# Kept transposes, own transposes, attention order and the by-row seed: one edit of a macaron layer on eight cores

## The chip, the cores and the metric

One Trainium2 chip, eight cores, each with TensorE (PE), VectorE (DVE), ScalarE (ACT), GpSimd (POOL) and SyncE (SP). The metric is the device time in microseconds of the slowest core. All times below are microseconds unless marked ns; times inside a run count from the start of the span.

## The reference, cut to what matters

Two sequences of 1024 tokens, 128 wide; four experts with 512 hidden units, two of them chosen per token.

```python
x = x + 0.5 * ffn(layernorm(x))
x = x + attention(layernorm(x), W)
x = x + 0.5 * ffn(layernorm(x))

def ffn(x):
    topk_vals, topk_idx = top_k(x @ wr + br, 2)
    gates = softmax(topk_vals)
    y = gelu(x @ w1[e] + b1[e]) @ w2[e] + b2[e]          # every expert e
    c = gelu(b1[e]) @ w2[e] + b2[e];  c_sum = c.sum(experts)
    return sum over the two chosen of gates * (y - c[chosen] + c_sum)

def attention(x, W):
    probs = softmax(x @ x.T / sqrt(128))
    vac = where(probs < 0.01, probs, 0).sum(-1)
    sparse = where(probs < 0.01, 0, probs);  sparse /= sparse.sum(-1) + 1e-9
    return sparse @ x + 0.01 * (vac broadcast) @ W.T
```

## The kernel before, in words

Four cores share a sequence. Each core computes the first FFN for all 1024 tokens of its sequence, since attention needs all of them as keys, and attention and the second FFN for its own 256 tokens (two tiles of 128, t = 0 and 1, also the two query tiles q). Tokens lie on partitions for norms and residuals, and are transposed by PE (a product with an identity) for the layers. Every engine has an order written out by hand; semaphores carry what crosses engines. `sp`, `pe`, `act`, `pool`, `dve` are the five programs.

**Units and shares.** The work of both FFNs is a list of 48 units (32 of the first FFN) of one or two hidden tiles by 512 or 256 tokens. `up(u)` (L386 to L392) is the first layer: three products on rounded parts (hi*hi, lo*hi, hi*lo) into one of four banks `h_ps`; ACT's `gelu(u)` writes it; `down(u)` is the second layer into one of three banks `y_ps`. PE runs `up(u + 3)` ahead of `down(u)`. Where a unit is direct, GELU gives `h_full` and plain float32 products follow; otherwise ACT writes a rounded `h_hi` and the whole, and DVE's `split(u)` the rest (L975). Shares gather units: shares 0 to 6 are computed with features on partitions, `gate` (L989) multiplies them by gates broadcast through DRAM, `back` (L510) transposes the sums and `residual` (L1004) adds them. Shares 7 and 8 (units 28 to 31, tokens 512 to 767 and 768 to 1023 of expert 3) and 9 to 12 (the own FFN, one per expert) go by rows: `rows_down` (L426) has tokens on partitions, and `residual_by_rows` (L1026) multiplies by a gate per row and adds to X in one instruction. The constant `c_sum - c` per expert (`y_shift`) enters a by-row share through `shift_rows` (L418): PE transposes the broadcast column into the bank as a seed, one instruction per tile. A float32 product of 128 columns is two PE instructions.

**Opening.** SP loads x0, x1, then weights; ACT's queue loads the first half of w1 of expert 0, b1, the second half, the constants. `norm_stats`, `norm_var` (DVE: statistics, aggregation, an operation that adds epsilon), `rstd` (POOL's power, L814), `normalise` (DVE, L870), `x_T` (PE, L478), `x_hi` (ACT, L641) and `x_lo` (DVE, L879) make the first-layer input of one part; parts 0 and 1 are two tiles each, part 2 is four. `w1_first_hi/lo` split the halves of w1. On DVE the third part is normalised ahead of `router_rank(0)` and `router_choice(0)`; POOL's `w2_split_lo` (L801) starts after that choice. On PE `x_T(2)` is issued at u = 3 ahead of `up(6)`; unit 8 is the first with part 2.

**Attention.** Keys come in parts 0 (tiles 0 to 3), 1 (4 and 5) and END (6 and 7). `normed_T` (L534) transposes a normalised part, `aT_copy` (ACT) copies it, `scores(c, q)` (L542), `exp(c, q)` (ACT, L715, with its sum), `threshold(q)` (DVE, L1064), `keep(q, i)` (DVE, L1071: the mask by pieces, three pieces for q = 0 and two for q = 1), `kept_T` (PE, L549), `keptT_copy` (ACT), `attend` (PE, L559), `attention_sums` (DVE, seven kinds of small operations for both q, L1077 to L1090), `attention_vacuum` (L1095), `attention_out` (L1101). Then `own_norm_start` and `normalise` for each own tile, `x_T` (parts 3 and 4) and `own_ups` (L406), the first products of the own FFN. The order of scores is part 0 for both q, then for each q parts 1 and END.

Of the kernel before, what the change touches and what calls it, by code (L numbers as in the profile page):

```python
# [7 lines left out]
ALU = mybir.AluOpType  # L8
# [16 lines left out]
BLOCKS = [("x0", 256), ("w1_first0", 256), ("x1", 256), ("b1", 16), ("w1_first1", 256), ("w1_1", 512), ("w2_0", 512),  # L25
# [9 lines left out]
def build(nc, data, out):  # L35
# [87 lines left out]
    with ExitStack() as ctx:  # L123
# [15 lines left out]
        w1_raw, w1_hi, w1_lo = sb("w1_raw", [P, E, H]), sb("w1_hi", [P, E, H], F32R), sb("w1_lo", [P, E, H], F32R)  # L139
# [4 lines left out]
        b1_col = sb("b1_col", [P, K])  # L144
# [4 lines left out]
        neg_half = sb("neg_half", [P, NT])  # L149
        before = sb("before", [P, E, E])  # L150
        c_exp, c_sum, y_shift = sb("c_exp", [P, E]), sb("c_sum", [P, 1]), sb("y_shift", [P, E])
# [10 lines left out]
        class Norm:  # L162

            def __init__(self, kind):
                self.stats = sb(f"{kind}_stats", [P, NT, 6])
                self.mean_var = sb(f"{kind}_mean_var", [P, NT, 2])
                self.var_eps = sb(f"{kind}_var_eps", [P, NT])
# [3 lines left out]
                self.eps_done = sem(f"{kind}_eps_done")  # L171
# [34 lines left out]
        b1_in, consts_in = sem("b1_in"), sem("consts_in")  # L206
# [3 lines left out]
            sem(n) for n in ("zeroed", "ident_done", "before_done", "ones_done", "warm_zero"))  # L210
        wr_zero, wr_hi_done, wr_done = sem("wr_zero"), sem("wr_hi_done"), sem("wr_done")
# [6 lines left out]
            sem(n) for n in ("xT_ps", "own_xT_done", "xT_hi_done", "xT_lo_done", "logit_ps"))  # L218
        router, tanh_done = sem("router"), sem("tanh_done")
# [9 lines left out]
        keptT_ps, keptT_done, att_ps_done, att_small, att_vac, att_out = (  # L229
            sem(n) for n in ("keptT_ps", "keptT_done", "att_ps_done", "att_small", "att_vac", "att_out"))  # L230
# [39 lines left out]
        assert END_UNITS == [FFN1_UNITS - 2, FFN1_UNITS - 1]  # L270
# [3 lines left out]
        def part_of(part, transposed):  # L274

            first, n = X_PARTS[part]
            return transposed[:, first * P:(first + n) * P]

# [25 lines left out]
        SCORE_ORDER = [(0, q) for q in range(OT)] + [(c, q) for q in range(OT) for c in range(1, NPART)]  # L304

        def scored(c, q):

            return SCORE_ORDER.index((c, q)) + 1

# [18 lines left out]
        def _(sp):  # L328
# [5 lines left out]
            def load_w1(e):  # L334
                sp.dma_start(w1_raw[:, e, :], block_of(f"w1_{e}")).then_inc(w1_in[e], 16)
# [29 lines left out]
        def _(pe):  # L365
# [70 lines left out]
            def down(u):  # L436
# [3 lines left out]
                if by_rows(share):  # L440
                    if first:
                        shift_rows(share)
# [827 lines left out]
```

## Time and profile before

| what | value |
|---|---|
| median of 3 runs (lowest, highest) | 93.92 (93.47, 95.16) |
| the profiled execution's own time | 93.13 |
| its span on the slowest core (core 2) | 91.3 |
| spans of the eight cores | 90.3 to 91.3 |
| PE, DVE, ACT, POOL busy on core 2 | 85.1, 62.7, 57.3, 20.8 |
| granted clock of PE in all 40 slices | 9 or more tenths of full speed |

1.8 of the profiled time lie outside the span. Rows of a timeline are: start, time from the first start to the last end, engine, line, operation, what it writes and reads, count, and in brackets the idle time ahead of it with what ended it. "PEld" is PE's load of weights, "ACTq" and "SPq" the issue of DMAs. The ends of PE's products are modelled, so successive starts say more than ends.

### The profile page before, as it was taken

The numbers are of one execution on the slowest core, as the hardware profiler recorded it, in microseconds if no ns is written. First come the engines' busy times: TensorE is split into PE (matmuls) and PEld (weight loads), VectorE is DVE, ScalarE is ACT, GpSimd is POOL, SyncE is SP. The second block draws the span as 40 slices with busy tenths as digits, with TensorE's granted clock in tenths as the row PEclk, the third lists the DMA queues.
The fourth block names the chain that finished last, engine by engine and source line by source line (L and its number), as shares of the span: only waits on it lengthen the run. The fifth ranks groups of instructions, "written<-read, shape, count | busy, mean of one in ns | idle before, by whom it ended". The sixth has DMA issues, their size and how long they took to land.

```text
span 91.3 us, 1545 instructions; the slowest of 8 cores (90.3 to 91.3 us)
## 1 busy us (share of the span) xinstructions
PE 85.1 (93%) x497; PEld 71.3 (78%) x497; DVE 62.7 (69%) x210; ACT 57.3 (63%) x123; POOL 20.8 (23%) x33
## 2 busy tenths in 40 slices
PE   3999999979999999999999999997979989999990
PEld 3756898846868888888888999972649969999980
DVE  2185549987979997979987979879299662620141
ACT  0614998655789668687696747527765776974300
POOL 5033370560000096655050004044000220000000
PEclk9999999999999999999999999999999999999999
DMA  1989930000920003910000000000000000000001
GB/s 40 210 186 297 304 143 4 0 11 18 344 104 0 0 11 111 305 43 0 0 0 7 0 0 0 0 0 4 0 0 7 0 0 0 0 0 7 0 0 57
DMA packets 2863, 5.05 MB, mean 55 GB/s; under 512 B 680, under 2 KB 1576, under 8 KB 2600
## 3 DMA queue, kind: packets, MB, share of 16 engines
q1 hardware_dynamic: 2136, 4.56, 16.2%
q10 hardware_dynamic: 720, 0.41, 1.9%
q8 instruction: 4, 0.07, 0.3%
q14 instruction: 3, 0.02, 0.1%
HBM read 4.80 MB, written 0.16 MB: 54 GB/s over the span
## 4 chain that ended last, share of the span: by engine, by line
PE 79%; DMA 7%; DVE 6%; issue 2%; ACT 1%; ACTq 1%; DVEq 0%
PE y_ps L426 10%; PE h_ps L389 9%; PE h_ps L392 9%; PE h_ps L386 9%; DMA w_raw<-data 7%; PE y_ps L465 6%; PE y_ps L462 6%; PE y_ps L467 6%; PE y_ps L466 6%; PE h_ps L406 3%; PE y_ps L559 2%; PE prep_ps L559 2%; PE h_ps L549 2%; DVE X L1026 2%; DVE att_stats L855 1%
## 5 line engine op out<-in xcount | busy, mean ns | idle before, releaser
L975 DVE TENSOR_TENSOR h_lo<-h_ps,h_hi 128x512 fp32r<-128x512 f32 x22 | 15.1, 686 | 3.1 <-ACT h_ps L664 2.8
L660 ACT ACTIVATE h_hi<-h_ps,b_col 128x512 fp32r<-128x512 f32 x17 | 11.7, 689 | 7.3 <-PE h_ps L392 6.6
L664 ACT ACTIVATE h_full<-h_ps,b_col 128x256 f32<-128x256 f32 (+1 forms) x28 | 12.2, 496 | 5.2 <-PE h_ps L392 5.2
L386 PE MATMUL h_ps<-xT_hi,w_hi 128*128 128x512 f32 (+1 forms) x40 | 15.4, 385 | 0.0
L664 ACT ACTIVATE h_ps<-h_ps,b_col 128x512 f32<-128x512 f32 x22 | 14.4, 656 | 0.8 <-PE h_ps L392 0.8
L389 PE MATMUL h_ps<-xT_hi,w_lo 128*128 128x512 f32 (+1 forms) x40 | 14.0, 350 | 0.1
L392 PE MATMUL h_ps<-xT_lo,w_hi 128*128 128x512 f32 (+1 forms) x40 | 14.1, 352 | 0.0
L426 PE MATMUL y_ps<-w_raw,h_full 128*128 128x128 f32 x88 | 11.3, 275 | 0.0
L426 PEld LDWEIGHTS y_ps<-w_raw,h_full 128*128 128x128 f32 x88 | 10.5, 191 | 0.0
L465 PE MATMUL y_ps<-h_hi,w_lo 128*128 128x512 f32 x22 | 8.9, 407 | 0.6 <-issue 0.6
L386 PEld LDWEIGHTS h_ps<-xT_hi,w_hi 128*128 128x128 f32 x40 | 7.5, 188 | 2.1 <-issue 0.5
L389 PEld LDWEIGHTS h_ps<-xT_hi,w_lo 128*128 128x128 f32 x40 | 7.5, 188 | 1.8 <-issue 0.5
L467 PE MATMUL y_ps<-h_hi,w_hi 128*128 128x512 f32 x22 | 8.7, 394 | 0.0
L466 PE MATMUL y_ps<-h_lo,w_hi 128*128 128x512 f32 x22 | 8.7, 393 | 0.0
L392 PEld LDWEIGHTS h_ps<-xT_lo,w_hi 128*128 128x128 f32 x40 | 7.5, 188 | 1.2 <-DVE xT_lo L879 0.2
L1026 DVE SCALAR_TENSOR_TENSOR X<-y_ps,row_gates,X 128x128 f32<-128x128 f32 x11 | 3.5, 347 | 7.2 <-PE y_ps L426 7.1
L796 POOL TENSOR_TENSOR w_lo<-w_raw,w_hi 128x512 fp32r<-128x512 f32 x3 | 3.9, 1297 | 16.1 <-DVE y_sum L989 12.3
L814 POOL TENSOR_TENSOR ffn_rstd<-ffn_var_eps,neg_half 128x2 f32<-128x2 f32 (+2 forms) x5 | 3.6, 724 | 15.1 <-DVE ffn_var_eps L864 15.1
L566 PE MATMUL h_ps<-warm 128*128 128x512 f32 x13 | 5.6, 601 | 1.5 <-DVE warm L1110 1.5
L462 PE MATMUL y_ps<-h_full,w_raw 128*128 128x256 f32 (+1 forms) x20 | 6.1, 421 | 0.0
L814 POOL TENSOR_TENSOR att_rstd<-att_var_eps,neg_half 128x1 f32<-128x1 f32 (+2 forms) x4 | 3.0, 750 | 13.6 <-DVE att_var_eps L864 13.6
L801 POOL TENSOR_TENSOR w_lo<-w_raw,w_hi 128x512 fp32r<-128x512 f32 x4 | 5.1, 1295 | 3.8 <-DVE tanh_in L941 3.5
(151 smaller groups left out, 163.2 us busy)
## 6 DMA issues: line engine op xcount, KB each, us to landing
gate_all<-gate_dram SPq DMA_DIRECT2D x2, 1024.0 KB, 6.1
w_raw<-data SPq DMA_DIRECT2D x7, 256.0 KB, 7.8
X<-data SPq DMA_DIRECT2D x2, 128.0 KB, 3.5
w_raw<-data ACTq DMA_DIRECT2D x2, 128.0 KB, 5.3
X<-data SPq DMA_DIRECT2D x1, 256.0 KB, 8.6
const_in<-data ACTq DMA_DIRECT2D x1, 70.0 KB, 7.7
y<-X ACTq DMA_DIRECT2D x1, 64.0 KB, 1.6
y<-X SPq DMA_DIRECT2D x1, 64.0 KB, 1.6
```

What stands on the lines that cost most here:

```text
L386: mm(ps, hi, hi_x, start=True, stop=False)
L389: mm(ps, lo, hi_x, start=False, stop=False)
L392: last = mm(ps, hi, lo_x, start=False, stop=True)
L426: last = mm(rows_ps(share, t), h_full[:, u % NBUF, i * n + t * P:i * n + (t + 1) * P], w2_raw[:, k, :], start=False, stop=(k % HT == HT - ...
L462: last = mm(ps, w2_raw[:, k, :], h_full[:, b, cols], start=start, stop=stop)
L465: mm(ps, w2_lo[:, k, :], hi, start=start, stop=False)
L466: mm(ps, w2_hi[:, k, :], lo, start=False, stop=False)
L467: last = mm(ps, w2_hi[:, k, :], hi, start=False, stop=stop)
L660: nc.scalar.activation(h_hi[:, b, cols], h_ps[:, b, cols], ACT.Gelu, bias=b1_col[:, k:k + 1])
L664: last = nc.scalar.activation(full[:, b, cols], h_ps[:, b, cols], ACT.Gelu, bias=b1_col[:, k:k + 1])
L814: gp.tensor_tensor(norm.rstd[:, t], norm.var_eps[:, t], neg_half[:, t], ALU.pow).then_inc(norm.rstd_done, 1)
L975: ve.tensor_tensor(h_lo[:, b, :], h_ps[:, b, :], h_hi[:, b, :], ALU.subtract).then_inc(h_lo_done, 1)
```

## The change

- **Loads.** b1 has no DMA of its own: its 16 columns follow the second half of w1 of expert 0 in one block of 272 columns.
- **Epsilon.** The statistics get a third group of count 0 with sum of squares epsilon * 128, set once; `norm_var` has no second operation, and POOL's power reads the variance.
- **Opening order.** ACT rounds the second w1 half ahead of `x_hi(0)`, and DVE takes its remainder ahead of `x_lo(0)`. DVE ranks and chooses for chunk 0 ahead of normalising part 2; POOL's second-layer split waits for that normalisation. PE issues `x_T(2)` after `up(6)`.
- **Shift.** `shift_rows` is gone. PE transposes the four columns once at u = 12 (`shift_broadcast`), ACT copies the bank to `shift_all`, and DVE adds gate times shift to X, four times in units 18 to 22 and eight times after the own router (`add_shift`). The first product of a by-row share starts its bank.
- **End of the first FFN.** Unit 29's first tile, `back(BASE)`, its second tile; DVE runs `residual` ahead of `residual_by_rows(7)`.
- **Attention opening.** Part 1 is normalised on ACT (`normalise_part1`, Identity with scale and bias from `shift_of_norm`); scores of part 1 for both q ahead of END's transposes; exp in a new order, with the first kept copy ahead of the last exp.
- **Attention end.** `kept_T(1, 1)` ahead of `attend(0, 2)`; `x_T` of the first own tile ahead of the last product of `attend(1, 1)`; the sums are taken per q, those of q = 1 behind `own_norm_start(0)`.
- **Waits.** `gelu` and `split` lose a wait on `h_used`, `residual_by_rows` loses up to three.

```diff
-BLOCKS = [("x0", 256), ("w1_first0", 256), ("x1", 256), ("b1", 16), ("w1_first1", 256), ("w1_1", 512), ("w2_0", 512),
+BLOCKS = [("x0", 256), ("w1_first0", 256), ("x1", 256), ("w1_first1_b1", 272), ("w1_1", 512), ("w2_0", 512),
...
+        SCORE_ORDER = [(c, q) for c in range(NPART) for q in range(OT)]
+        EXP_ORDER = [(0, 0), (0, 1), (1, 0), (END, 0), (1, 1), (END, 1)]
...
+            def shift_broadcast():
+                pe.wait_ge(c_step, 3)
+                for e in range(E):
+                    last = mm(prep_ps[:, e * P:(e + 1) * P], y_shift[:, e:e + 1].to_broadcast([P, P]), ident[:],
+                              start=True, stop=True, is_transpose=True)
+                last.then_inc(shift_ps, 1)
...
             for u in range(END_UNITS[0]):
-                if u == 3:
-                    x_T(OWN_PART - 1)
                 if u + LAG < FFN1_UNITS:
                     up(u + LAG)
+                if u == 3:
+                    x_T(OWN_PART - 1)
...
+                if u == 12:
+                    shift_broadcast()
...
-                down(u)
+                if u < BACK_UNIT:
+                    down(u)
+            pe.wait_ge(h_gelu, BACK_UNIT + 1)
+            rows_down(BACK_UNIT, range(OT - 1))
             back(BACK_BASE, 1)
-            shift_rows(LAST_ROW_SHARE)
+            rows_down(BACK_UNIT, range(OT - 1, OT))
+            rows_bank_free(LAST_ROW_SHARE)
...
             W_row_sums()
+            for q in range(OT):
+                scores(1, q)
             normed_T(END)
-            for c, q in SCORE_ORDER[OT:]:
-                scores(c, q)
+            for q in range(OT):
+                scores(END, q)
...
             kept_T(1, 0)
+            kept_T(1, 1)
             attend(0, 2)
-            kept_T(1, 1)
             attend(1, 0)
-            attend(1, 1)
-
+            attend(1, 1, (N // 2, N - P))
             x_T(OWN_PART)
+            attend(1, 1, (N - P, N))
...
             w1_first_hi(0)
+            w1_first_hi(1)
             x_hi(0)
-            w1_first_hi(1)
             x_hi(1)
-            act.wait_ge(b1_in, 16)
...
+            def normalise_part1():
+                act.wait_ge(nmr_done, 1)
+                first, n = PARTS[1]
+                for t in range(first, first + n):
+                    nc.scalar.activation(aN[:, t, :], X[:, t, :], ACT.Identity, bias=neg_mean_rstd[:, t - first:t - first + 1],
+                                         scale=att_norm.rstd[:, t:t + 1]).then_inc(part1_done, 1)
...
             aT_copy(0)
+            normalise_part1()
+            exp(0, 0)
             aT_copy(1)
+            exp(0, 1)
             aT_copy(END)
+            exp(1, 0)
+            exp(END, 0)
+            exp(1, 1)
+            keptT_copy(0, 0)
+            exp(END, 1)
...
-            pool.wait_ge(router, router_ops(1) - 1)
+            pool.wait_ge(ffn_norm.y_done, NT)
...
-                ve.tensor_scalar(norm.var_eps[:, tiles], norm.mean_var[:, tiles, 1], LN_EPS, None,
-                                 ALU.add).then_inc(norm.eps_done, 1)
...
+            def add_shift(e, tile, row, count):
+                if count == 1:
+                    dve.wait_ge(shift_done, 1)
+                wait(dve, shift_added, count - (OT if tile < OT else NT))
+                xt = X[:, tile, :]
+                ve.scalar_tensor_tensor(out=xt, in0=shift_all[:, e, :], scalar=row_gates[:, row, e:e + 1], in1=xt,
+                                        op0=ALU.mult, op1=ALU.add).then_inc(shift_added, 1)
...
+            def full_sum(q):
+                one = slice(q, q + 1)
+                ve.tensor_tensor(Z[:, one], Z_part[:, q, END:END + 1], Z_early[:, one], ALU.add).then_inc(att_small[q], 1)
+                dve.wait_ge(att_small[q], 1)
+                ve.reciprocal(inv_Z[:, one], Z[:, one]).then_inc(att_small[q], 1)
...
-            normalise(ffn_norm, ffn_normed, 3, *X_PARTS[2])
             router_rank(0)
             router_choice(0)
+            normalise(ffn_norm, ffn_normed, 3, *X_PARTS[2])
...
+            threshold(0)
+            keep(0, 0)
+            keep(0, 1)
+            early_sum(1)
+            keep(0, 2)
+            threshold(1)
+            full_sum(0)
+            keep(1, 0)
+            keep(1, 1)
+            kept_sums(0)
+            attention_vacuum(0)
             attention_out(0)
             own_norm_start(0)
+            full_sum(1)
+            kept_sums(1)
+            attention_vacuum(1)
             normalise(ffn_norm, ffn_normed, OWN_PART + 1, 0, 1)
...
+            for e in range(E):
+                for t in range(OT):
+                    add_shift(e, t, t, GT + OT * e + t + 1)
```

`kept_sums(q)` is what `attention_sums` was but for the two operations of `full_sum(q)`, for one q.

## Rows read from the trace of the kernel before

**Rows 1.** The chain that ended last, by engine (page, part 4).
```profile
PE 79%; DMA 7%; DVE 6%; issue 2%; ACT 1%; ACTq 1%; DVEq 0%
```
**Rows 2.** The same chain in order of time, core 2: start, duration, what.
```profile
1.67 6.77 DMA w_raw<-data
```
**Rows 3.** Who waited for whom, core 2: total, times, longest.
```profile
ACT h_hi L660 <- PE h_ps L392: 6.6, 10, 1.5
...
DVE h_lo L975 <- ACT h_ps L664: 2.8, 6, 0.7
...
PEld h_ps L389 <- DVE w_lo L885: 0.3, 1, 0.3
...
PEld h_ps L386 <- ACT w_hi L641: 0.2, 1, 0.2
```
**Rows 4.** Timeline of DVE in the opening, core 2.
```profile
5.39 0.48 DVE L855 BATCH_NORM_STATS2 ffn_stats<-X 128x6 f32<-128x128 f32 x2
...
6.09 0.60 DVE L870 TENSOR_SCALAR ffn_normed<-X,ffn_mean_var,ffn_rstd 128x128 f32<-128x128 f32 x2 [0.22 <-POOL ffn_rstd L814]
```
**Rows 5.** DMA issues of x0 and x1, core 2: count, size, time to landing.
```profile
X<-data SPq DMA_DIRECT2D x2, 128.0 KB, 3.5
```
**Rows 6.** Timeline around the transposes of part 2, core 2.
```profile
16.32 0.60 PE L478 MATMUL prep_ps<-ident,ffn_normed 128*128 128x128 f32 x4
...
19.54 0.68 DVE L879 TENSOR_TENSOR xT_lo<-prep_ps,xT_hi 128x512 fp32r<-128x512 f32 x1
...
19.75 0.47 PE L465 MATMUL y_ps<-h_hi,w_lo 128*128 128x512 f32 x1 [0.56 <-issue]
...
20.98 0.39 PE L392 MATMUL h_ps<-xT_lo,w_hi 128*128 128x512 f32 x1
```
**Rows 7.** Timeline from the end of the first FFN to the first scores, core 2.
```profile
55.74 0.38 PE L418 MATMUL y_ps<-ident,y_shift 128*128 128x128 f32 x2
...
55.96 1.95 PE L426 MATMUL y_ps<-w_raw,h_full 128*128 128x128 f32 x16
...
56.65 1.11 DVE L870 TENSOR_SCALAR aN<-X,att_mean_var,att_rstd 128x128 f32<-128x128 f32 x4
56.80 1.28 ACT L645 ACT_TABLE_LOAD   x1
...
60.62 1.94 PE L542 MATMUL h_ps<-aT 128*128 128x512 f32 x4
...
61.64 0.35 DVE L1026 SCALAR_TENSOR_TENSOR X<-h_ps,row_gates,X 128x128 f32<-128x128 f32 x1 [0.39 <-issue]
```
**Rows 8.** Timeline of DVE at the first own residual, core 2.
```profile
80.88 0.61 DVE L1026 SCALAR_TENSOR_TENSOR X<-y_ps,row_gates,X 128x128 f32<-128x128 f32 x2 [1.03 <-PE y_ps L426]
```
**Rows 9.** Timeline of the last scores and the first threshold, core 2.
```profile
63.66 0.38 ACT L641 ACTIVATE aT<-y_ps 128x256 f32<-128x256 f32 x1 [0.37 <-PE y_ps L534]
...
64.76 0.70 PE L542 MATMUL y_ps<-aT 128*128 128x256 f32 x2
...
66.08 0.21 DVE L1064 TENSOR_SCALAR Z_thresh<-Z_part,Z_early 128x1 f32<-128x1 f32 x1 [0.59 <-ACT expS L715]
```
**Rows 10.** Timeline of the kept scores and the first own tile, core 2.
```profile
67.35 0.86 ACT L641 ACTIVATE keptT<-h_ps 128x256 f32<-128x256 f32 x2 [0.51 <-PE h_ps L549]
...
68.68 0.74 DVE L1071 SCALAR_TENSOR_TENSOR kept<-expS,Z_thresh 128x512 f32<-128x512 f32 x1
...
69.36 0.15 DVE L1077 TENSOR_TENSOR Z<-Z_part,Z_early 128x2 f32<-128x2 f32 x1
...
70.40 0.61 DVE L1095 SCALAR_TENSOR_TENSOR X<-w_sum_all,vac_share,X 128x128 f32<-128x128 f32 x2
...
70.93 0.34 DVE L1101 SCALAR_TENSOR_TENSOR X<-y_ps,inv_den,X 128x128 f32<-128x128 f32 x1
...
72.66 0.34 DVE L870 TENSOR_SCALAR ffn_normed<-X,ffn_mean_var,ffn_rstd 128x128 f32<-128x128 f32 x1 [0.65 <-POOL ffn_rstd L814]
...
73.76 1.60 PE L406 MATMUL h_ps<-own_xT,w_raw 128*128 128x128 f32 x12 [0.37 <-ACT own_xT L641]
```

More of the change, by code:

```diff
@@ L426, in rows_down @@
                         last = mm(rows_ps(share, t), h_full[:, u % NBUF, i * n + t * P:i * n + (t + 1) * P], w2_raw[:, k, :],
-                                  start=False,
+                                  start=(k % HT == 0 and (t == 0 or share in (LAST_ROW_SHARE, LAST_SHARE))),
                                   stop=(k % HT == HT - 1 and (t == n // P - 1 or share in (LAST_ROW_SHARE, LAST_SHARE))))
@@ L441, in down @@
                     if first:
-                        shift_rows(share)
+                        rows_bank_free(share)
                     pe.wait_ge(h_gelu, u + 1)
@@ L532, in normed_T @@
                 for t in range(n):
-                    pe.wait_ge(att_norm.y_done, first + t + 1)
+                    if c == 1:
+                        pe.wait_ge(part1_done, t + 1)
+                    else:
+                        pe.wait_ge(att_norm.y_done, first + t + 1 - (OT if c == END else 0))
                     last = transpose(aT_ps_of(c)[:, t * P:(t + 1) * P], aN[:, first + t, :], ident[:])
@@ L550, in kept_T, with attend @@
                 last.then_inc(keptT_ps, 1)
-            def attend(q, i):
+            def attend(q, i, keys_of=None):
                 pe.wait_ge(keptT_done, piece_count(q, i))
-                first, end = PIECES[q][i]
+                first, end = keys_of or PIECES[q][i]
                 if i == 0:
@@ L854, in norm_stats, with norm_var @@
                 for t in range(first, first + n):
[L855 to L857 removed]
+                    ve.bn_stats(norm.stats[:, t, 0:6], X[:, t, :]).then_inc(norm.stats_done, 1)
+            def norm_var(norm, first, n, tiles_before):
                 for i in range(n):
@@ L861, in norm_var @@
                 last.then_inc(norm.var_done, 1)
-                dve.wait_ge(norm.var_done, part)
-                tiles = slice(first, first + n)
-                ve.tensor_scalar(norm.var_eps[:, tiles], norm.mean_var[:, tiles, 1], LN_EPS, None,
-                                 ALU.add).then_inc(norm.eps_done, 1)
             def normalise(norm, dst, part, first, n):
@@ L871, in normalise, with shift_of_norm @@
                                      ALU.subtract, ALU.mult).then_inc(norm.y_done, 1)
+            def shift_of_norm():
+                dve.wait_ge(att_norm.rstd_done, 2)
+                first, n = PARTS[1]
+                ve.scalar_tensor_tensor(out=neg_mean_rstd[:], in0=att_norm.mean_var[:, first:first + n, 0], scalar=-1.0,
+                                        in1=att_norm.rstd[:, first:first + n], op0=ALU.mult, op1=ALU.mult).then_inc(nmr_done, 1)
             def x_lo(part):
@@ new lines, in kept_sums @@
+            def kept_sums(q):
+                one = slice(q, q + 1)
+                dve.wait_ge(kept_done, piece_count(q, len(PIECES[q]) - 1))
+                ve.tensor_reduce(kept_sum[:, one], kept_part[:, q, 0:len(PIECES[q])], AX.X, ALU.add).then_inc(att_small[q], 1)
+                dve.wait_ge(att_small[q], 3)
+                ve.tensor_tensor(vac[:, one], Z[:, one], kept_sum[:, one], ALU.subtract).then_inc(att_small[q], 1)
+                ve.scalar_tensor_tensor(out=den[:, one], in0=Z[:, one], scalar=SUM_EPS, in1=kept_sum[:, one],
+                                        op0=ALU.mult, op1=ALU.add).then_inc(att_small[q], 1)
+                dve.wait_ge(att_small[q], 4)
+                ve.tensor_tensor(vac_share[:, one], vac[:, one], inv_Z[:, one], ALU.mult).then_inc(att_small[q], 1)
+                dve.wait_ge(att_small[q], 5)
+                ve.reciprocal(inv_den[:, one], den[:, one]).then_inc(att_small[q], 1)
@@ L1192, in _ @@
                 norm_stats(att_norm, tile, 1)
-                norm_var(att_norm, c + 1, tile, 1, tile)
-            for c in range(1, len(ATT_NORMS)):
+                if t == 0:
+                    shift_of_norm()
+                norm_var(att_norm, tile, 1, tile)
+            for c in range(2, len(ATT_NORMS)):
                 normalise(att_norm, aN, c + 1, *ATT_NORMS[c])
```

181 lines of the change are left out of this document (83 added, 98 removed).

## The prediction

> **What bounds the kernel now.** First the chain that ended last: 79% of the span is TensorE (PE), and besides it only the DMA of the opening stands out [rows 1]. That DMA is the second half of w1 of expert 0: issued at 1.67, landed at 8.44 [rows 2]. Then the waits: PE waits for ACT's rounding of that half (0.2) and DVE's remainder of it (0.3), while in the middle ACT and DVE wait for others, not PE for them [rows 3]. So the stages differ: the opening is bound by a transfer, the first FFN by PE, the attention by a chain through POOL, DVE, ACT and PE, the own FFN at the end by PE again. A PE instruction saved or added counts in full in the first FFN and in the own FFN; in the attention only what stands on the chain counts.
>
> **The opening.** Four edits. (a) The epsilon operation between variance and POOL's power is gone, as a third group in the statistics carries it. DVE's first normalisation starts at 6.09 behind POOL; without that step it starts when DVE is free, 5.39 + 0.48 = 5.87: 0.21 earlier [rows 4]. The third group makes each aggregation read 9 numbers instead of 6; three numbers more are taken as nothing. The four extra small memsets run while DVE waits for x0. (b) b1's own DMA is gone and its columns ride behind w1's second half, which moves up one place in ACT's queue, beside x1. PE's two waits for it, 0.2 + 0.3, go [rows 3]; next late is the remainder of x1's transpose, which the third product of unit 2 needs: I take 0.15 back for it. (c) The half now loads beside x1, so x1 can come later. x1 landed 3.5 after its issue at about 1.2, so near 4.7 [rows 5], 0.7 before DVE asks for it at 5.39 [rows 4]. 128 KB more beside it costs from nothing to 1.15 (the half shared the queues with 256 KB of w1 of expert 1 from 4.7 to 8.44, some 0.1 MB per us); beyond the slack that is 0 to 0.46. I take 0.2, as x0's and x1's quick landings lie nearer. So PE is ahead by 0.21 + 0.5 - 0.15 - 0.2 = 0.36, between 0 and 0.56.
>
> The rule that speaks against (b) is in the Trainium skill, "DMA: Bandwidth & Descriptors", section "How a descriptor splits into AXI transactions": a row that doesn't start on a 256-byte boundary costs an extra, partly used transaction. The new rows are 1088 bytes long, so most start off it; by that the half would land some tens of per cent later, an estimate that eats part of the slack of (c). No run here shows it yet.
>
> (d) The first router goes ahead of the third normalisation on DVE, POOL's second-layer split waits for the normalisation instead of the router, and PE transposes part 2 after unit 6's first product instead of before it. The PE wait of 0.56 at 19.75 [rows 6] is for that split and mostly goes. But the late transpose takes its place: from the transposes at 16.32 to the end of x_lo at 19.54 + 0.68 = 20.22 is 3.90, through ACT's copy, ACT's two GELUs of unit 6 and DVE's subtraction, all in that order. The transposes now start one unit of first products (0.70, three of 0.23) later, at 17.02 less the lead; x_lo ends at 20.92 less the lead; unit 8's third product, which ran at 20.98 [rows 6], needs it. So of the 0.56 nothing stays and the gain is the lead, 0.36. The slowest of eight cores counts; the cores lie 1.0 apart, and a core that x1 binds gains less. I take -0.3 for the opening, between -0.8 and +0.3.
>
> **The shift.** Twelve 0.11 transposes that seeded the by-row shares (two each ahead of shares 7 to 12) go. The price of 0.11 is the step from 55.74 to 55.96 for two [rows 7]. Added are four on PE at unit 12, +0.44 on the path; one ACT copy of 512 columns, 0.6, hidden by ACT's 6.6 of waiting for PE; four DVE additions of 0.35 in units 18 to 22, hidden by DVE's own waits, 2.8 in all [rows 3], and by a lead of two units; without that cover they would cost 1.4. Eight more additions come after the last router, 8 x 0.30 = 2.4: the first own residual, which DVE began at 80.88 after 1.03 of idling [rows 8], is then some 1.4 late, but PE needs a bank again only two shares later, some 4 us on. Nothing.
>
> **The attention opening.** All in the clock of before, with PE's last first-layer product at the same moment. Without the seed, unit 28 starts at 55.74 instead of 55.96; the second transposition back stands in the middle of unit 29, and the eight products of share 8's second tile end at 60.18, 0.44 earlier [rows 7]. On DVE the residual follows the normalisation, which ends at 56.65 + 1.11 = 57.76; part 1's statistics move by only 0.15. Without the epsilon steps and with fewer waits ahead of its instructions (0.39 of sequencer time before 61.64 [rows 7]) the last tile is updated near 61.1 instead of 61.64 and normalised by about 63.0. ACT's two new normalisations of part 1 end near 61.55; PE isn't there before 61.97: 60.18 and four 512-wide products, 1.8. So both are hidden. Identity on ACT isn't shown in the trace; a normalisation costs 0.3 to 0.4 there.
>
> Then PE's order decides: two transposes of part 1 at 61.97; copy some 0.5 later, 62.51 to 62.89 (before, 63.66 to 64.04 [rows 9]); scores (1,0) and (1,1) start 0.1 later, at 62.98, and take 0.54 + 0.43, to 63.95; only then come the last tiles' transposes, though these tiles were ready at 63.0. Their copy ends at 64.81, the END scores start at 64.86 (before, 64.76), the threshold follows 1.32 later as before: 66.18 against 66.08 [rows 9]. So about 0.9 of earlier statistics is lost behind two score products, and the stage ends 0.1 later. Bounds: -0.8 if PE takes the transposes in time, +0.4.
>
> **Kept scores and own start.** Let T be the first threshold, 66.08. ACT's first copy of kept transposes starts at T + 1.27 [rows 10], and the last exp is now queued behind it: copy to T + 1.65, exp and its sum to T + 2.06, second threshold T + 2.17 instead of T + 1.14. DVE has the third mask done by T + 1.89 and idles 0.28; threshold and two dependent sums then take 0.44. The last mask, T + 2.60 to T + 3.34 before [rows 10], ends at T + 4.02. PE has its transposes ahead of the end of the first product: four of 0.11, then eight instructions of that product, and 0.26 of hand-overs: DVE's attention_out(0) starts at T + 5.6, before at 70.93 = T + 4.85. From there to the normalised own tile was 1.73, of which DVE idled 0.65 for POOL [rows 10]. Without epsilon DVE is free 0.87 after the start; but now the second query's sums stand ahead of the normalisation: 1.04 for the same sort of chain (69.36 to 70.40) and 0.31 for its vacuum term [rows 10]. Start + 2.22, where POOL alone would allow 1.52. The transposes of own rows, put ahead of the last product, hold PE for this, and the second query's result with it. The own first layer follows 1.10 after the normalisation (72.66 to 73.76): T + 8.92, before T + 7.68: +1.24. Bounds: +0.2 if the q = 1 sums and the last exp hide, +1.7.
>
> Behind it PE is bound as before; the shares 10 to 12 lose six instructions: -0.66; share 9's two lie beside waits.
>
> **Sum**: -0.30 + 0.44 + 0.10 + 1.24 - 0.66 = +0.82. The profiled execution took 93.13, so 93.95. That execution lies 0.79 under the median of the three runs shown and 0.34 under the fastest of them; I add 0.35 for it: 94.3.
>
> **Rivals.** (1) *The attention tail hides.* If DVE's small sums run beside POOL's power and the second mask isn't late, the own part starts 0.2 after its old distance to T instead of 1.24: 94.3 - 1.04 = 93.3; if also PE's order at the opening lets the early statistics through, 0.9 more, 92.4; with the opening at its best end 91.9, and with both epsilon steps of the own rows (0.21 each) 91.5. For it: before, the same kind of sums cost nothing because DVE was idle; against it: in the new order they stand behind attention_out(0), which has to wait for PE. (2) *Slower: the half lands late and ACT waits for it in order.* ACT now rounds the second half ahead of x0's transposed copy. If the half gains only its earlier issue, it lands near 8.0, the copy moves from 7.1 to 8.4 and the first product by 1.3, against 0.4 of gains elsewhere: +0.9 in place of -0.3, 95.5. It decides from a landing after some 6.4. For it: the half took 6.77 [rows 2]; against: x1, in whose place in the queues it now is, took 3.5 [rows 5]. (3) *Slower: Identity isn't in the table that exp uses.* Two loads of 1.28 [rows 7], one hidden before part 1's statistics are there and one on the way to the first exp, some +1.6: 95.9. Against it: Copy ran beside both tables without a load. The Trainium skill, "ScalarE: Activation LUTs", section "Table sets: the hidden batching unit", says that identity stands in every set as filler; by that this rival falls. No run here shows it yet. (4) *The change doesn't do what it says* at the own part: the seeds were hidden, so the 0.66 isn't won: 95.0. Against it: PE has no wait there.
>
> **Chances.** Forecast, a loss of about 1%: 0.56. Rival 1 0.26 (half of it at its full size). Rival 2 0.10, rival 3 0.03, rival 4 0.05. A measurement of this kernel tells about 2% from no change; against 93.13 + 0.35 the bounds are 91.6 and 95.4. Faster by over 2%: 0.13; within 2%: 0.66; slower by over 2%: 0.21, of it 0.08 from the forecast's own upper end, where the tail costs 1.7 and the opening gives nothing. Range 92.0 to 95.9.
>
> **What would show it.** Right: PE's wait at 9.39 is gone; a wait of some 0.5 ahead of unit 8's third product and none before the END transposes' tiles; the last exp behind the first kept copy; DVE busy with small sums between the first own power and its normalisation while PE idles over 1 us at the own transposes; DVE's eight additions without a PE wait. Wrong: ACT waiting for w1's second half with x0's transposes done; a third table load in the attention; PE without a wait between the products and the own first layer; or an attention whose first threshold comes clearly earlier, counted from the end of the first FFN.

## The result and the profile after

The changed kernel takes 95.5 us (median of six executions, 95.36 to 95.67) beside 93.7 for the kernel before (also the median of six), a ratio of 1.019 by the medians. The forecast was 94.3 with a range of 92.0 to 95.9: the time lies in the range, but the loss is about 2% where about 1% was forecast, and the forecast's sum has no term for what makes the difference. Ratios are taken over undisturbed executions (this one is then 1.023, interval 1.020 to 1.027), and executions in which two or more cores of a die had a mean clock of 0.97 or less, whatever the kernel, are left out below, which leaves none of the kernel before on the chip of `fill`, `pe_order`, `act_order` and `own_undone`.

In the chain that ended last, on the slowest core (core 1), the opening's DMA is gone (7% before [rows 1]) and PE has taken its place, with 6% of the span in products of zeros that stand ahead of the first transposes:
```profile
PE 87%; issue 4%; DVE 3%; ACT 2%; POOLq 1%; POOL 1%; DVEq 0%
```
The view of the cores shows what the prediction didn't look for. The granted clock is the share of PE's full speed that it was given. Before, all eight cores had a mean of 1.00 and spans of 90.3 to 91.3; after:
```profile
core 1: 93.8 us, clock 0.982
core 2: 91.8 us, clock 1.000
...
core 6: 93.6 us, clock 0.982
core 7: 91.1 us, clock 1.000
```
Four cores keep the clock, with spans of 91.1 to 91.9; the other four show 0.982 or so and 92.5 to 93.8. Which cores these are changes from execution to execution; in each of the six there was at least one, and the slowest core is the time. The windows of core 1 show where the mean comes from (columns: stretch, its length, busy time and instructions of PE, PE's weight loads, DVE, ACT and POOL, then PE's granted clock, DMA share, GB/s):
```profile
64.00:65.00 1.00, 0.53 (x5) 0.21 (x3) 0.00 (x0) 0.46 (x2) 0.00 (x0) 1.00 0.00 0
...
66.00:67.00 1.00, 0.11 (x1) 0.00 (x0) 0.67 (x4) 0.55 (x4) 0.00 (x0) 1.00 0.00 0
67.00:68.00 1.00, 0.84 (x4) 0.40 (x4) 1.00 (x6) 0.44 (x2) 0.00 (x0) 1.00 0.00 0
68.00:69.00 1.00, 0.54 (x5) 0.57 (x6) 0.73 (x6) 0.59 (x3) 0.00 (x0) 1.00 0.00 0
69.00:70.00 1.00, 1.00 (x8) 1.00 (x7) 1.00 (x3) 0.00 (x0) 0.00 (x0) 0.51 0.10 25
70.00:71.00 1.00, 1.00 (x6) 1.00 (x6) 0.94 (x8) 0.60 (x1) 0.00 (x0) 0.50 0.00 0
```
PE idles between the scores and the attention products, and then, just as its long run of transposes and products begins, works at 0.50, the lower of its two levels (1.2 of 2.4 GHz), until past 72: six to eight instructions per us where core 2 does eleven or twelve. Core 6 does much the same. On cores 0 and 4 the clock falls before that run, with the first kept transposes under way and one wait still ahead; core 0:
```profile
66.00:67.00 1.00, 0.74 (x4) 0.40 (x4) 1.00 (x6) 0.26 (x1) 0.00 (x0) 0.94 0.00 0
67.00:68.00 1.00, 0.57 (x3) 0.40 (x3) 0.73 (x5) 0.76 (x4) 0.00 (x0) 0.50 0.00 0
```

Core 2 keeps its clock and so shows the change itself. PE's timeline there (start, duration, group, in brackets the idle time before it):
```profile
62.72 1.13 PE L566 MATMUL h_ps<-aT 128*128 128x256 f32 x4 [0.25 <-ACT aT L674]
63.69 0.38 PE L556 MATMUL y_ps<-ident,aN 128*128 128x128 f32 x2
64.54 0.70 PE L566 MATMUL y_ps<-aT 128*128 128x256 f32 x2 [0.47 <-ACT aT L674]
...
66.66 0.84 PE L573 MATMUL h_ps<-ident,kept 128*128 128x128 f32 x4 [0.98 <-DVE kept L1132]
68.02 0.68 PE L583 MATMUL y_ps<-aN,keptT 128*128 128x128 f32 x4 [0.53 <-ACT expS L756]
...
73.98 0.33 PE L497 MATMUL y_ps<-ident,ffn_normed 128*128 128x128 f32 x1 [0.92 <-DVE ffn_normed L914]
74.14 0.39 PE L583 MATMUL prep_ps<-aN,keptT 128*128 128x128 f32 x2
74.67 1.60 PE L424 MATMUL h_ps<-own_xT,w_in_sb 128*128 128x128 f32 x12
76.64 0.33 PE L497 MATMUL y_ps<-ident,ffn_normed 128*128 128x128 f32 x1 [0.36 <-DVE ffn_normed L914]
```
and DVE's, beside [rows 9, 10]:
```profile
65.86 0.21 DVE L1125 TENSOR_SCALAR Z_thresh<-Z_part,Z_early 128x1 f32<-128x1 f32 x1 [0.81 <-ACT expS L756]
...
67.98 0.21 DVE L1125 TENSOR_SCALAR Z_thresh<-Z_part,Z_early 128x1 f32<-128x1 f32 x1 [0.24 <-ACT expS L756]
...
71.63 0.35 DVE L1167 SCALAR_TENSOR_TENSOR X<-y_ps,inv_den,X 128x128 f32<-128x128 f32 x1 [0.83 <-PE y_ps L583]
...
73.58 0.34 DVE L914 TENSOR_SCALAR ffn_normed<-X,ffn_mean_var,ffn_rstd 128x128 f32<-128x128 f32 x1
74.67 0.35 DVE L1167 SCALAR_TENSOR_TENSOR X<-prep_ps,inv_den,X 128x128 f32<-128x128 f32 x1 [0.74 <-PE prep_ps L583]
76.24 0.35 DVE L914 TENSOR_SCALAR ffn_normed<-X,ffn_mean_var,ffn_rstd 128x128 f32<-128x128 f32 x1 [0.49 <-POOL ffn_rstd L862]
```
The first threshold T is 65.86. The first attention output comes at T + 5.77 (before T + 4.85), the first own layer on PE at T + 8.81 (before T + 7.68): the sequence that was forecast, each step within 0.2. But look at the last product of the second query tile, at 74.14: it stands behind the own transposes, which wait 0.92 for DVE, so the second attention output (74.67) waits 0.74 for PE. The second tile is normalised at T + 10.38; before, at T + 8.83. That is 1.55 later, and the prediction followed only the first tile.

Inside a stage the cores agree to 0.02 us, so stages are compared more finely than times can be. The table is read from the timelines of all runs, on cores whose clock stayed: E is the end of PE's last first-layer product of the first FFN (median of the cores), T the first threshold, and from T to the first own layer, to the second own normalisation, and to the start of the last group of residuals. Each ratio is to the kernel before on the same chip.

| kernel | E | E to T | T to own layer | T to 2nd own norm. | T to last residual | time, us | ratio to before |
|---|---|---|---|---|---|---|---|
| before | 55.3 | 10.17 | 7.68 | 8.83 | 22.48 | 93.7 | |
| after, clock kept | 55.7 | 10.05 | 8.81 | 10.38 | 23.19 | | |
| after, core 1 | | 10.05 | 10.33 | 11.90 | 24.69 | 95.5 | 1.023 |
| fill | 55.6 | 10.05 | 8.82 | 10.38 | 23.19 | 94.1 | |
| pe_order | 55.7 | 10.05 | 8.31 | 9.12 | 22.14 | 94.4 | |
| act_order | 55.5 | 10.05 | 8.40 | 9.96 | 22.77 | 93.6 | |
| own_undone | 55.6 | 10.05 | 7.52 | 8.67 | 21.48 | 92.8 | |
| undone_fill | 56.0 | 10.05 | 7.71 | 8.86 | 21.67 | 92.6 | 0.989 (0.986 to 0.993) |
| no_shift | 55.2 | 10.49 | 7.71 | 8.86 | 22.53 | 93.5 | 1.000 (0.997 to 1.004) |
| no_opening, clock kept | 57.1 | 10.05 | 7.71 | 8.86 | 21.66 | 94.2 | 1.007 (1.003 to 1.011) |
| no_opening2 | 55.7 | 10.05 | 7.70 | 8.86 | 21.66 | 92.7 | 0.997 (0.994 to 1.000) |
| end_first | 55.6 | 9.16 | 7.72 | 8.88 | 21.67 | 91.6 | 0.984 (0.980 to 0.989) |
| fill_xT | 56.0 | 10.05 | 8.82 | 9.54 | 22.65 | 93.6 | 1.004 (1.000 to 1.007) |
| no_attopen | 55.8 | 9.02 | 7.72 | 8.87 | 21.67 | 91.5 | 0.982 (0.978 to 0.986) |
| before_gap, clock kept | 55.2 | 10.17 | 8.68 | 9.73 | 23.36 | | |
| before_gap, core 0 | | 10.18 | 10.08 | 11.26 | 24.90 | 94.9 | 1.015 (1.011 to 1.018) |

On cores that keep the clock the change costs 0.4 at E, gives 0.12 back to T, and costs 0.71 behind T: 1.0 us. On cores 1 and 6, whose clock fell at the start of the dense run, 24.69 - 23.19 = 1.50 come on top, all behind T; on cores 0 and 4 it is 1.1, as PE waits in part of the time at the lower clock. The time grows by less than the two together, as the cores lie 1 apart anyway and the one that falls need not be the one that would have been last.

### The profile page after: what moved, and what is told of

Read it like the earlier page. It is cut to its first block, busy times and chain, and to the rows that moved or that the text cites. A ratio compares the mean times of both kernels' runs of the same rounds, so it can differ in the third digit from the quotient of the medians.

```text
span 93.8 us, 1487 instructions; the slowest of 8 cores (91.1 to 93.8 us)
## 1 busy us (share of the span) xinstructions
PE 86.0 (92%) x489; PEld 72.6 (77%) x489; DVE 64.7 (69%) x222; ACT 58.1 (62%) x126; POOL 20.6 (22%) x33
## 4 chain that ended last, share of the span: by engine, by line
PE 87%; issue 4%; DVE 3%; ACT 2%; POOLq 1%; POOL 1%; DVEq 0%
PE y_ps L445 10%; PE h_ps L410 10%; PE h_ps L404 9%; PE h_ps L407 9%; PE h_ps L590 6%; PE y_ps L484 6%; PE y_ps L481 6%; PE y_ps L486 5%; PE y_ps L485 5%; PE h_ps L566 3%; PE y_ps L583 3%; PE h_ps L573 2%; PE h_ps L424 2%; PE prep_ps L510 1%; PE h_ps L445 1%
## 5 line engine op out<-in xcount | busy, mean ns | idle before, releaser
L693 ACT ACTIVATE h_hi<-h_ps,w_in_sb 128x512 fp32r<-128x512 f32 x17 | 11.7, 690 | 7.1 <-PE h_ps L410 7.0
L697 ACT ACTIVATE h_ps<-h_ps,w_in_sb 128x512 f32<-128x512 f32 x22 | 14.5, 658 | 0.8 <-PE h_ps L410 0.8
L697 ACT ACTIVATE h_full<-h_ps,w_in_sb 128x256 f32<-128x256 f32 (+1 forms) x28 | 12.2, 491 | 4.4 <-PE h_ps L410 4.4
L844 POOL TENSOR_TENSOR w_lo<-w_in_sb,w_hi 128x512 fp32r<-128x512 f32 x3 | 3.9, 1286 | 17.9 <-DVE y_sum L1039 12.5
L862 POOL TENSOR_TENSOR ffn_rstd<-ffn_mean_var,neg_half 128x2 f32<-128x2 f32 (+2 forms) x5 | 3.7, 732 | 18.5 <-DVE ffn_mean_var L908 18.5
L590 PE MATMUL h_ps<-warm 128*128 128x512 f32 x13 | 6.2, 649 | 1.5 <-DVE warm L1176 1.5
L590 PEld LDWEIGHTS h_ps<-warm 128*128 128x128 f32 x13 | 4.0, 327 | 2.3 <-DVE warm L1176 1.5
L849 POOL TENSOR_TENSOR w_lo<-w_raw,w_hi 128x512 fp32r<-128x512 f32 x4 | 5.1, 1283 | 2.9 <-DVE ffn_normed L914 2.5
```

The source lines that it names most:

```text
L590: mm(h_ps[:, NBUF - 1, :], warm[:, 0:P], warm[:], start=True, stop=True)
L693: nc.scalar.activation(h_hi[:, b, cols], h_ps[:, b, cols], ACT.Gelu, bias=b1_col[:, k:k + 1])
L697: last = nc.scalar.activation(full[:, b, cols], h_ps[:, b, cols], ACT.Gelu, bias=b1_col[:, k:k + 1])
```

## The experiments

The theory: the forecast sum is about right for a core that keeps its clock, and the rest is PE's clock, which falls because PE idles longer between the scores and the attention products. The rival: the order of the tail costs all of it, and the clock is a sign beside it.

**fill**: the idle places filled with products that nobody reads.
```diff
             normed_T(END)
+            fill(0, 2)
             for q in range(OT):
                 scores(END, q)
+            fill(1, 4)
             kept_T(0, 0)
             kept_T(0, 1)
+            fill(1, 2)
             attend(0, 0)
```


> The changed kernel with eight 128x512 products of zeros in PE's idle places of the attention: two ahead of the END scores, four ahead of the first kept transposes, two ahead of the first attention product; nothing reads what they write. At 0.21 us each (512 columns at the pitch of the up products' 0.11 for 256) they fill idle time of 0.47, 0.98 and 0.53 us and delay nothing by more than 0.1. Theory A (the clock): the granted clock stays at 1.00 on every core, spans of 91.1 to 92.3, time 93.6 to 94.1. Rival B (the order of the tail costs the whole 1.8 us on the path, the clock is a sign beside it): 95.2 to 95.7. Rival C (the products get in the way of the kept transposes): above 95.7.

No core's mean clock is below 0.998 in any of its four executions, 93.87 to 94.30, 1.4 below the changed kernel (which was measured in another session). Every distance behind T is the changed kernel's to 0.01, so no order moved; PE is busy where it idled and the clock stays:
```profile
66.00:67.00 1.00, 1.00 (x5) 0.58 (x4) 0.57 (x2) 0.65 (x4) 0.00 (x0) 1.00 0.00 0
...
69.00:70.00 1.00, 1.00 (x12) 1.00 (x11) 1.00 (x3) 0.29 (x1) 0.00 (x0) 1.00 0.13 25
70.00:71.00 1.00, 1.00 (x11) 0.85 (x9) 0.94 (x8) 0.72 (x2) 0.00 (x0) 1.00 0.00 0
```
(core 3, the same columns). The rival falls: the order of the tail is untouched, and what the clock cost is gone.

**pe_order, act_order, own_undone**: parts of the tail put back.
```diff
 pe_order
             kept_T(1, 0)
-            kept_T(1, 1)
             attend(0, 2)
+            kept_T(1, 1)
             attend(1, 0)
-            attend(1, 1, (N // 2, N - P))
+            attend(1, 1)
             x_T(OWN_PART)
-            attend(1, 1, (N - P, N))
 act_order
-            keptT_copy(0, 0)
             exp(END, 1)
+            keptT_copy(0, 0)
```
own_undone has both, and DVE's masks and sums as before, the sums of both query tiles together.

> The changed kernel with PE's order of the kernel before behind the thresholds: the last kept transposes behind the third attention product of the first query tile, the own transposes behind the last attention product. If PE's order makes the first attention output late, it comes about 0.45 us earlier after the first threshold (5.8 to 5.3: four transposes of 0.11) and the own first layer 0.3 to 0.45 earlier on cores whose clock stays; the clock still falls on some cores under theory A, as the idle time ahead of the kept transposes stays: 95.0 to 95.3. If VectorE's sums make it late, no change: 95.3 to 95.7.

> The changed kernel with the last exponential ahead of the first kept copy on ScalarE. The first attention product waits for the copy (0.3 later) instead of the last exponential; PE's idle time of 0.53 us ahead of it becomes 0.2 to 0.3, and the second threshold comes 0.4 earlier. Theory A: the clock still falls on some cores, time 95.1 to 95.5, undisturbed cores 0.1 to 0.3 shorter. If that idle time alone lowers the clock, it stays at 1.00 on every core and the time is 93.4 to 93.9.

> The changed kernel with the whole order of the kernel before behind the scores (exponentials, masks, sums of both query tiles together, PE's order); opening, attention opening and shift stay changed. The own start comes 1.0 to 1.2 us earlier after the first threshold (7.7 for 8.8), so undisturbed cores have spans of 90.1 to 91.1. Theory A with the idle time ahead of the kept transposes as the cause of the lower clock: it still falls on some cores, 94.0 to 94.6. Rival B (the order behind the scores is all, and the clock goes with it): no core at the lower clock, 92.4 to 93.0.

pe_order was expected 0.45 shorter on cores with their clock and is 1.05 shorter behind T (22.14 for 23.19): the first attention output gains 0.5, the second 1.26. The clock falls as expected, on at least one core in every execution; the time, 94.4, is below the 95.0 to 95.3 expected. act_order gains 0.42 (expected 0.1 to 0.3), and the clock, expected to fall, stayed on all cores in three of four executions: with one wait gone the fall is rarer, in these few. own_undone gains 1.71, and two of four kept the clock; its 92.8 is the time expected of the rival, though the clock does fall in the other two. With 1.05 for PE's order and 0.42 for ScalarE's, 0.24 is left for DVE's masks and split sums and for what the parts do together; no run has that part alone.

**fill_xT**: of the two edits in PE's order, only the own transposes put back, on top of fill.
```diff
-            attend(1, 1, (N // 2, N - P))
-            x_T(OWN_PART)
-            attend(1, 1, (N - P, N))
+            attend(1, 1)
+            x_T(OWN_PART)
```


> fill with one edit: the own transposes behind the last attention product instead of inside the second one; the kept transposes stay ahead of the first product's end. If the own transposes hold the second attention output, it comes 0.7 to 0.8 us earlier after the first threshold (8.81 in fill), PE's 0.36 of waiting at the second own transposes goes, and the last residual comes 0.4 to 0.6 earlier after the threshold (23.19): spans of 91.2 to 91.5, clock 1.00 on every core, time 93.4 to 93.7. Rival (the kept transposes' place is the whole of the 1.06 that pe_order gained): 23.1 to 23.2 again, 94.0.

0.54 shorter behind T, with the first own layer at the same T + 8.82: all of it is the second tile's. PE's rows of core 2 show the products no longer cut and the second own transposes without their wait:
```profile
70.98 1.95 PE L583 MATMUL prep_ps<-aN,keptT 128*128 128x128 f32 x16
73.63 0.33 PE L497 MATMUL y_ps<-ident,ffn_normed 128*128 128x128 f32 x1 [0.70 <-DVE ffn_normed L921]
...
75.77 0.27 PE L497 MATMUL y_ps<-ident,ffn_normed 128*128 128x128 f32 x1
```
By subtraction the other 0.51 of pe_order is the place of the kept transposes; it is also what the first attention output gained there.

**before_gap**: the other way round, the kernel before with one order of the changed kernel, which makes PE wait for the last exponential. In the kernel before, PE waits ahead of the first kept transposes alone (core 2):
```profile
66.88 0.91 PE L549 MATMUL h_ps<-ident,kept 128*128 128x128 f32 x4 [0.55 <-DVE kept L1071]
67.79 0.71 PE L559 MATMUL y_ps<-aN,keptT 128*128 128x128 f32 x4
```
```diff
-            for c, q in SCORE_ORDER[OT:]:
+            for c, q in SCORE_ORDER[OT:-1]:
                 exp(c, q)
+            keptT_copy(0, 0)
+            exp(*SCORE_ORDER[-1])
...
```


> The kernel before with one order of the changed kernel: the first kept copy ahead of the last exponential on ScalarE, so that PE waits for that exponential ahead of its first attention product. Undisturbed cores 0.3 to 0.5 longer than the kernel before's. Theory A (PE's idle time between the scores and the attention products lets the clock fall): on some cores the clock falls to 0.50 near 67 to 72 us and these are 1.2 to 1.9 longer, the time 94.5 to 95.3 beside 93.5. Rival (something else of the change lowers the clock): 1.00 on every core, 93.8 to 94.1.

94.9, ratio 1.015 (1.011 to 1.018), and in five of six executions at least one core has a mean clock of 0.982 or less. Cores that keep it are 0.9 longer behind T (23.36 for 22.48), more than expected. On core 0, PE's rows and then one of its windows:
```profile
66.22 0.91 PE L549 MATMUL h_ps<-ident,kept 128*128 128x128 f32 x4 [0.55 <-DVE kept L1073]
67.58 0.68 PE L559 MATMUL y_ps<-aN,keptT 128*128 128x128 f32 x4 [0.46 <-ACT expS L715]
68.48 0.97 PE L549 MATMUL h_ps<-ident,kept 128*128 128x128 f32 x4 [0.21 <-DVE kept L1073]
```
```profile
69.00:70.00 1.00, 1.00 (x7) 1.00 (x6) 1.00 (x8) 0.52 (x1) 0.00 (x0) 0.50 0.00 0
```
Its first own layer comes at T + 10.08, on cores with their clock at T + 8.68: 1.40 for the clock, without any other edit of the change. In the kernel before, a core fell in 3 of 45 executions. So the added idle time is enough to bring the fall about; filling it, in the changed kernel, is enough to keep the clock. (The sixth execution, without a fall, took 94.89 as well: one core had a span of 93.1 at a clock of 0.999, so the fall isn't all that makes a core late.)

**undone_fill**: own_undone and fill together.

> The changed kernel with the order of the kernel before behind the scores (as in own_undone) and the eight idle-time products of fill. Theory A: the clock stays at 1.00 on every core, spans of 89.6 to 90.7 as the undisturbed cores of own_undone, time 92.2 to 92.6. Rival: the products cost 0.3 or more on the path (spans of 90 to 91.1, time 92.6 to 93.0), or the clock falls all the same on some core (93.0 to 93.5).

No core's mean clock is below 0.998 in six executions, as the theory had it: 92.64 (expected 92.2 to 92.6), 1.1% faster than the kernel before. The products aren't free here: T to the own layer grew by 0.19, as two of them stand ahead of an attention product that no longer waits. It is the base of the runs below.

**no_shift**: the seeds back on PE, no broadcast, no additions on DVE.

> undone_fill with the shift seeded on PE again, as in the kernel before: no broadcast into shift_all, no additions of it on VectorE, two seed transposes ahead of each share by rows. By the prediction's terms the shift's move brought 0.66 in the own shares and cost 0.44 for the broadcast, so 0.2 longer than undone_fill (spans of 89.8 to 90.9). Rival (the seeds were hidden in the own shares): 0.3 to 0.5 shorter. Rival (the broadcast is hidden on PE): 0.5 to 0.7 longer.

0.9 longer than undone_fill, beyond all three expectations. The stages say why: from unit 5's down product to E the broadcast costs 0.44 (35.33 for 34.89, on all cores), E to T gets 0.44 from four seeds, and T to the end 0.86 from eight. The eight additions on DVE show nowhere.

**no_opening, no_opening2**: the opening of before on undone_fill; the second also with GpSimd's split where it was.
```diff
 no_opening2, on GpSimd
-            pool.wait_ge(ffn_norm.y_done, NT)
+            pool.wait_ge(router, router_ops(1) - 1)
             w2_split_lo(0)
```


> undone_fill with the opening of the kernel before: b1 by a DMA of its own ahead of the second half of w1, the orders of ScalarE, VectorE and PE up to the third unit as before. If the opening's gain of 0.3 to 0.41 that the trace shows at units 4 to 8 reaches the end: 0.3 to 0.4 longer than undone_fill. If it is given back before the attention: no difference (within 0.1).

> no_opening with GpSimd's second-layer split behind the first router again, as in the kernel before (no_opening left it behind the third normalisation, and there VectorE's two comparisons of the router took 1.11 and 1.31 us beside it instead of 0.22). If these slow comparisons made no_opening's 1.2 us: comparisons at 0.22 again, unit 8's third product without its wait of 1.08, and against undone_fill only the opening's own 0.3 to 0.4: spans of 90.7 to 91.1, time 92.9 to 93.2. Rival (the opening's order itself is worth 1.2): 91.6 again.

no_opening's cores came out 1.2 longer (E at 57.1) where 0.3 to 0.4 was expected, for a reason of its own: GpSimd's split, released early, ran beside the router's comparisons (last section). no_opening2 mended it: comparisons at 0.23 and 0.22, E at 55.7. That is within 0.3 of undone_fill and of the changed kernel, so the opening's gain isn't found at E. The medians of all its cores lie 0.5 below those of the kernel before on its chip, undone_fill's 0.4; the ratios of the times say 0.7% in favour of the new opening. Whether it gains anything stays open between 0 and 0.7 us; the expected 0.3 to 0.4 isn't shown.

**no_attopen**: the attention opening of before (residuals, normalisation, scores, copies and exponentials in the old order) on undone_fill. **end_first**: only PE's order there.
```diff
 end_first
+            normed_T(END)
             for q in range(OT):
                 scores(1, q)
-            normed_T(END)
-            fill(0, 2)
             for q in range(OT):
                 scores(END, q)
```


> undone_fill with the attention opening of the kernel before: residuals, normalisation of part 1 on VectorE, scores, copies and exponentials in their old order; shift and own part as in undone_fill. From the end of the first FFN to the first threshold undone_fill takes 10.05; the kernel before took 10.17 with four seed transposes (0.44) in it. If the reordering costs, 9.6 to 9.8 and the time 0.2 to 0.5 shorter (spans of 90.0 to 90.3); if it gains, 10.2 to 10.5 and the time as much longer; if it only moves waits, 10.0 to 10.1.

> undone_fill with PE's transposes of the last two tiles ahead of the scores of part 1 (and without the two idle-time products there). The prediction said that the earlier statistics are lost behind two score products. If so, the END scores come 0.5 to 0.8 us earlier, counted from the end of the first FFN (8.74 in undone_fill), the first threshold with them (10.05), spans of 89.6 to 90.1, time 91.8 to 92.1. Rival (ScalarE's copies and exponentials, in order, set the END scores): 0 to 0.2 earlier, no difference in time.

Both beat every other version. no_attopen reaches T 1.03 earlier (expected at most 0.45) and takes 91.45; end_first gets 0.89 of it back (expected 0.5 to 0.8) by one move and takes 91.57. In end_first on core 2 the last transposes run ahead of the part-1 scores, and the END scores follow without a wait:
```profile
62.54 0.74 PE L556 MATMUL y_ps<-ident,aN 128*128 128x128 f32 x2
63.12 1.04 PE L566 MATMUL h_ps<-aT 128*128 128x256 f32 x4
63.99 0.59 PE L566 MATMUL y_ps<-aT 128*128 128x256 f32 x2
```

## Why the prediction came out as it did

**What it had no step for: the clock.** "All in the clock of before" stands ahead of the attention opening in the prediction. That is the assumption that failed, and none of the rivals was about it. The fall costs a core 1.1 to 1.5 us, and because the slowest of eight counts and the fall finds at least one in every execution, the whole program pays. That 95.5 still lies in the range is luck: the slow end of the range stood for a dearer tail and an opening without gain, not for this. Without the fall (fill) the changed kernel took 94.1 beside the forecast's 94.3, and this closeness is in part luck too, as the terms below miss both ways (+0.42 at E for +0.14, -0.12 for +0.10, +1.13 for +1.24, -0.42 for -0.66). A sign was there in the forecast itself: it had the exponential behind the kept copy, so PE waiting ahead of the first attention product; idle time was priced as lateness alone. The other wait comes from the attention opening: the part-1 scores no longer stand behind the END transposes, so that PE has run out of scores earlier and waits 0.98 ahead of the first kept transposes, before 0.55.

**Opening, -0.30.** The steps are seen: the half landed 4.3 us after its issue (core 1) instead of 6.77 [rows 2], PE's wait for it is gone, and PE's weight load for unit 8's third product waits 0.4 for the remainder of part 2, as forecast, though the product itself is only some 0.1 late. But the lead over the kernel before is 0.2 by the medians of the cores at unit 5's down product (20.38 for 20.60), and with the broadcast's 0.44 and 0.2 more that the products to E took in every changed version (34.89 for 34.69 even without the broadcast) E is 0.4 later. The 0.2 is not explained: it builds up evenly between 30 and 50, some 0.01 a unit with no wait, and no_opening2, which has the old opening, has it too. Forecast: 0.14 later.

**Broadcast, +0.44.** Measured 0.44.

**Attention opening, +0.10.** Measured -0.12, but not for the reasons given. no_attopen keeps the old order without seeds and epsilon steps and needs 9.02 where the kernel before needs 10.17: the edits left in it (no seeds, no epsilon steps, fewer waits) were worth 1.15 there, and the reordering costs 1.03. The prediction named the right place ("lost behind two score products", 0.9; end_first gets back 0.89), but took the loss only as a gain missed: it set the new order against the old one with its seeds, and so didn't see that the reordering itself is the loss.

**Own start, +1.24.** Measured +1.13 at the first own layer, and its parts behave as described: second threshold at T + 2.12 (forecast 2.17), first attention output at 5.77 (5.6), normalisation 1.95 behind it (2.22). The step that failed is which tile was followed. "The transposes of own rows, put ahead of the last product, hold PE for this, and the second query's result with it" was written and not priced: the second tile is 1.55 later, and it is the later tile that PE runs into, with its wait of 0.36 at 76.64. The second query's sums, which the prediction held for the main cost, can't be more than a small part: 0.24 of the 1.71 is left for all of DVE's edits.

**Own shares, -0.66.** The seeds were worth more, 0.86 with share 9's two, which were said to lie beside waits. In the changed kernel only 0.42 arrives (own layer to last residual 14.38 for 14.80), since the late second tile takes the rest. Rival 4 (seeds hidden) falls by no_shift.

**Rivals.** The second fell with the half's landing. The third fell with the table loads: three, as before, of 1.28 each, and none between exp's and GELU's. The rule that the prediction cited from the Trainium skill, "ScalarE: Activation LUTs", section "Table sets: the hidden batching unit", that identity is in every set, agrees with that. The other rule, "DMA: Bandwidth & Descriptors", section "How a descriptor splits into AXI transactions", can't be told from these runs: the half of 136 KB in unaligned rows took 4.3, the other half of 128 KB 3.1, beside other traffic. Rival 1 didn't happen in the changed kernel, but its 0.9 for statistics let through by PE's order is what end_first wins with one move.

## What to carry to other kernels

Where PE's work is chained to other engines, count its idle time over a stretch before and after an edit, not only what ends late: a wait that looks hidden can be paid in the clock of the dense work behind it, and the slowest core counts. When an instruction on an in-order engine is moved ahead to wait there, follow what stands behind it to its own end, here the second tile. And compare a reordering with the old order that has all the other edits too; here edits worth 1.15 hid one that costs 1.03.

## What the runs showed of the hardware

The granted clock fell to 0.50 for some 3 to 4 us in the middle of a kernel in which PE was busy nine tenths of the time. PE's named waits from the part-1 transposes to the third group of kept transposes add up to 0.25 + 0.47 + 0.98 + 0.53 = 2.23 us in the changed kernel and in pe_order (a core fell in every execution), 0.55 + 0.55 + 0.46 + 0.21 = 1.77 us in before_gap (in five of six), 0.25 + 0.47 + 0.98 = 1.70 in own_undone and act_order (in three of eight). Not all of this lies ahead of every fall: on cores 0 and 4 of the changed kernel and core 2 of pe_order the clock fell before the last wait, that for the exponential. In the kernel before it were 0.56 + 0.56, and in 3 of 45 executions (on two chips) one core had 0.982, at a place that no trace recorded. With the products of fill it was none of 57 executions of seven kernels; in the eighth, no_opening, whose PE waited 1.08 us more near 20, a core had 0.982 in four of twelve, again at a place not recorded. Which core falls is not settled by the order of the work, as all eight run the same.

DVE's two comparisons of the router took 1.11 and 1.31 us in no_opening, where they ran beside GpSimd's split, and 0.23 and 0.22 in no_opening2, where they didn't; in the former (core 3, DVE and POOL):
```profile
14.10 1.11 DVE L977 TENSOR_TENSOR greater<-logits 128x64 f32<-128x64 f32 x1
15.14 1.31 DVE L979 TENSOR_TENSOR equal<-logits 128x64 f32<-128x64 f32 x1
```
```profile
13.86 2.51 POOL L857 TENSOR_TENSOR w_lo<-w_raw,w_hi 128x512 fp32r<-128x512 f32 x2 [1.30 <-DVE ffn_normed L922]
```
Both comparisons read the logits twice from SBUF, and each ends with one of the split's two operations. The Trainium skill, "SBUF — State Buffer", section "Who interferes with whom", says that a DVE operation with two SBUF inputs contends with a GpSimd operation that reads SBUF, and that the order of issue decides which of them blocks. These rows agree: the split, at 13.86, started ahead of the first comparison at 14.10, and DVE's operations are the ones that grew. PE paid for it with 1.08 us at unit 8's third product. So the wait that holds GpSimd's split back until DVE's delicate part is over is worth more than it looks.
